# What three expert-weight loads wait for: a gather's landing, or the issue of two gathers

## The diff under test

GpSimd adds 1 to `s_pool` after the issue of the second of the first four gathers and again after the fourth, each time by a memset of one column of a new tile. `s_pool` stood at 7 before. SyncE starts the load of expert 17 once the count is 8, and those of experts 18 and 22 once it is 9. Before, it waited once, for the landing of the second gather, and then issued all three.

```diff
+        MARK = sb("MARK", [128, 2])
 ...
             pool.wait_ge(moved[b], use)
             for r in range(NEAR // 2):
                 gather_pair(r)
+                if r % 2 == 1:
+                    G.memset(MARK[:, r // 2:r // 2 + 1], 0.0).then_inc(s_pool, 1)
             pool.wait_ge(s_tidx, 1)
 ...
-            sp.wait_ge(sd_xg[1], 16)
-            for e in (17, 18, 22):
+            sp.wait_ge(s_pool, 8)
+            load_expert(17)
+            sp.wait_ge(s_pool, 9)
+            for e in (18, 22):
                 load_expert(e)
```

## The computation

```python
def _moe(x, sel, W1, W2):            # x: 1250 x 512, sel: two experts of each token
    ...
    buf = jnp.zeros((E, C, d), x.dtype).at[se, posc].add(xr)
    h = jax.nn.gelu(jnp.einsum('ecd,edf->ecf', buf, W1), approximate=False)
    y = jnp.einsum('ecf,efd->ecd', h, W2)
    out = y[se, posc] * keep[:, None].astype(x.dtype)
    return out.reshape(T, k, d)
...
x = x + expert_outputs.mean(axis=1)
```

## Baseline

| what | us |
|---|---|
| median of 3 executions | 546.79 (546.05 to 547.03) |
| profiled execution, its own time | 547.47 |
| its span in the profile | 545.6 |
| TensorE busy | 527.0 (97%) |
| VectorE busy | 346.7 (64%) |
| ScalarE busy | 254.9 (47%) |
| GpSimd busy | 89.8 (16%) |

### Its profile

How to read it: one execution, slowest core, us unless ns; L and a number is a source line. 1 busy time by engine, 2 the same in 40 slices (tenths; PEclk the granted TensorE clock), 3 DMA queues, 4 the chain that set the end, 5 groups by cost and what they waited for, 6 DMA issues and landing times.

```text
span 545.6 us, 8618 instructions
## 1 busy us (share of the span) xinstructions
PE 527.0 (97%) x2858; PEld 369.1 (68%) x2858; DVE 346.7 (64%) x985; ACT 254.9 (47%) x557; POOL 89.8 (16%) x119
## 2 busy tenths in 40 slices
PE   9899999999999999999999999997999999999896
PEld 7344544554599888899999999985555545454555
DVE  6979797889664655448886233497544444445667
ACT  4878586567455443046664211447434333434200
POOL 2304012000000000000000000004344444454200
PEclk9999999999999999999999999999999999999999
DMA  8600000000100009091008222987999999999978
GB/s 306 215 2 1 2 0 2 1 0 2 45 34 1 1 4 364 24 378 71 0 1 348 77 78 96 414 333 241 375 407 415 416 415 409 416 415 412 415 292 322
DMA packets 32426, 105.70 MB, mean 194 GB/s; under 512 B 4656, under 2 KB 10033, under 8 KB 25340
## 3 DMA queue, kind: packets, MB, share of 16 engines
q1 hardware_dynamic: 23852, 88.54, 41.9%
q0 software_dynamic: 4880, 9.78, 4.7%
q10 hardware_dynamic: 3648, 6.80, 3.4%
HBM read 93.48 MB, written 17.84 MB: 204 GB/s over the span
## 4 chain that ended last, share of the span: by engine, by line
PE 73%; DMA 14%; DVE 5%; issue 3%; SPq 2%; ACT 2%; DVEq 1%; POOL 0%; ACTq 0%; POOLq 0%
PE PS L540 8%; PE PS L539 8%; PE PS L541 8%; PE PS L628 6%; DMA BIG<-in_we 6%; PE PS L855 6%; PE PS L869 5%; PE PS L591 4%; PE PS L657 4%; PE PS L658 4%; PE PS L580 4%; DMA BIG<-xx_rows,TIDX 4%; PE PS L774 3%; PE PS L617 3%; DMA BIG<-y_rows 2%
## 5 line engine op out<-in xcount | busy, mean ns | idle before, releaser
L539 PE MATMUL PS<-ROUND 128*128 128x416 f32 (+3 forms) x232 | 83.9, 361 | 0.0
L540 PE MATMUL PS<-ROUND 128*128 128x416 f32 (+3 forms) x232 | 83.6, 360 | 0.0
L541 PE MATMUL PS<-ROUND 128*128 128x416 f32 (+3 forms) x232 | 83.4, 359 | 0.0
L869 PE MATMUL PS<-BIG 128*64 128x512 f32 x208 | 52.9, 592 | 0.2 <-DVE BIG L1295 0.2
L1109 DVE BATCH_NORM_STATS2 BST<-BIG 128x6 f32<-128x416 f32 (+1 forms) x36 | 20.7, 590 | 44.0 <-ACT BIG L1473 35.4
L539 PEld LDWEIGHTS PS<-ROUND 128*128 128x128 f32 (+1 forms) x232 | 43.5, 188 | 2.6
L541 PEld LDWEIGHTS PS<-ROUND 128*128 128x128 f32 (+1 forms) x232 | 43.5, 188 | 2.5
L540 PEld LDWEIGHTS PS<-ROUND 128*128 128x128 f32 (+1 forms) x232 | 43.5, 187 | 2.4
L657 PE MATMUL PS<-ROUND 128*128 128x416 f32 (+3 forms) x120 | 43.7, 364 | 0.0
L658 PE MATMUL PS<-ROUND 128*128 128x416 f32 (+3 forms) x120 | 42.2, 352 | 0.0
L989 DVE TENSOR_SCALAR BIG<-BIG 128x180 f16<-128x180 f16 (+20 forms) x157 | 42.2, 317 | 0.0
(11 more groups left out here) (276 smaller groups left out, 972.4 us busy)
## 6 DMA issues: line engine op xcount, KB each, us to landing
BIG<-in_we SPq DMA_DIRECT2D x46, 1024.0 KB, 20.6
BIG<-in_we SPq DMA_DIRECT2D x12, 512.0 KB, 13.7
y_rows<-KVB SPq DMA_DIRECT2D x19, 256.0 KB
BIG<-y_rows SPq DMA_DIRECT2D x9, 512.0 KB, 8.6
EXTRA<-in_we SPq DMA_DIRECT2D x4, 1024.0 KB, 19.4
XA<-in_we SPq DMA_DIRECT2D x4, 1024.0 KB, 14.8
BIG<-in_wqkvp SPq DMA_DIRECT2D x3, 1024.0 KB, 10.5
XA<-in_we SPq DMA_DIRECT2D x6, 512.0 KB, 26.3
```

The source lines that it names most:

```text
L539: mm(o, ah, bh, start=first, stop=False)
L540: mm(o, ah, bl, start=False, stop=False)
L541: return mm(o, al, bh, start=False, stop=last)
L869: ins = mm(PS[64 * j:64 * j + 64, b, :], HT[:, s, 128 * f2 + 64 * j:128 * f2 + 64 * j + 64], weights(2 * r + j, 1024 + 512 * f2, 512), sta ...
```

## A guess before measuring

The prediction took the DMA engines as the coming limit from some 382 us to the expert stage's end. Filled idle time, -1.3 us, less 0.2 us for gathers 3 and 4, gave about -1.1 us: 545.7 us, range 544.2 to 547.5.

## On the chip

Run time stayed within half a per cent, down by 0.19%.

The kernel with the change takes 545.62 us (median of 16 executions, 544.66 to 547.3), beside 546.87 us for the kernel before (16 executions, 546.05 to 548.77). The ratio is 0.9981, with a 95% interval of 0.9972 to 0.9989: a small gain, clear of the noise. The profiled execution took 545.63 us, its span is 543.8 us, 1.8 us less than before. A single profile moves by some tenths of a microsecond, so its differences say where time went, and the medians say how much.

What follows compares the result with a forecast made beforehand.

Steps and rivals of the forecast that it cites:

- the stage from 382 us on is limited by the DMA engines: From some 382 us to the expert stage's end, DMA is over 90% busy, so transfers that begin earlier end earlier.
- TensorE gets this back at the end: At the expert stage's end, the tail gives back no more than TensorE's waits for weights, 1.8 us.
- load 17 about 2 us earlier: On SyncE, load 17 is issued at 378.5 us, after the second gather's issue and a memset, instead of 380.6.
- the loads of experts 18 and 22 0.7 us later: On SyncE, loads 18 and 22 go out at about 381.4 us, after the fourth gather's issue, which costs little.
- 1.3 us of idle time as filled: Of 1.8 us idle DMA time in two 2 us stretches around load 17's issue, 1.3 us is filled.
- the 0.2 us taken off for the third and fourth gathers: At gathers 3 and 4, delay by the memsets and load 17 costs some 0.2 us of the gain.
- The largest of its chances: Whole kernel: 0.45 for faster by over 0.2%, beside 0.42 for within 0.2% and 0.13 for slower.
- The way to the other side: Load 17 shares engines with gathers 2 to 4, early pairs start 1.5 us late; 548.3 us. Slower by over 0.2%: 0.13.

## Looking back

### Why the prediction held, and the one term that missed

The kernel went from 546.87 to 545.62 us, where 545.7 was predicted. The main cause of the gain is the earlier start of a single load, that of expert 17, which used to wait for the second gather to land and now waits for its issue only. With that load alone moved, and the loads of experts 18 and 22 left waiting for the second gather's landing, the kernel took 545.62 us, the same as the full change. With those two loads alone moved it took 546.43 us, a ratio of 0.9997 (0.9988 to 1.0006) to the kernel before. Both have the change's two memsets, and so has a kernel with none of the loads moved, which took 546.33 us, a ratio of 0.9993 (0.9984 to 1.0002). So load 17 is worth 546.33 - 545.62 = 0.71 us with the other two loads in their old place, and 546.43 - 545.62 = 0.81 us with them in their new one. The other 0.4 to 0.5 us of the 1.25 lie between the kernel before and the two kernels with load 17 late; their intervals don't tell this from nothing, and whether the memsets have a part in it stays open.

Point by point:

- The prediction said that the stage from 382 us on is limited by the DMA engines, so that a stream which starts earlier ends earlier. That held. The engines' idle time at 378 to 382 us fell from 1.78 to 0.64 us, 1.14 us less. At the other end, from 516 to 522 us, the busy time of the stream fell from 2 x (1.01 + 0.86 + 0.11) = 3.96 us to 2 x (0.92 + 0.25) = 2.34 us, 1.6 us less. (The last of the three windows is left out after the change: its share of 0.22 all lies after 521 us, when the loads of the next step, issued from 520.31 us on, are under way.) Of these 1.6 us, some 0.3 us are likely the profile's own, since the first gather starts 0.30 us earlier in it. What was filled at the front came off at the end, some 140 us later.
- It said that TensorE gets this back at the end, by its waits for weights, 1.8 us in two waits, and no more than that. The profiles show this: the waits of 0.68 and 1.14 us are gone, and the last up product (the multiplication of a pair's rows by its up weights) starts 1.62 us earlier, though both kernels were level at 505 us.
- It put load 17 about 2 us earlier and the loads of experts 18 and 22 0.7 us later. Measured from the first gather's start, load 17 went out 1.95 us earlier and load 18 0.60 us later.
- It put 1.3 us of idle time as filled, and 1.14 us were; counted from the first gather's start, 1.0 us (a DMA share of 0.56 and 0.81 over 4 us).
- The term that missed is the 0.2 us taken off for the third and fourth gathers, which the memsets and load 17 were to delay. The memsets delay no gather: each lasts 0.12 us, and the four gathers start as far apart as before, 1.3 us from the second to the third and from the third to the fourth. And the fourth gather wasn't delayed but came in earlier: ScalarE, which had waited 2.54 us for its rows, found them there, because the loads of experts 18 and 22 now go out behind its issue (with those two loads alone moved, ScalarE didn't wait either; with load 17 alone moved it waited 2.15 us). The prediction had not looked at that wait at all. It was worth nothing here, as the runs show: with the fourth gather late again the gain stayed, and with it early by itself there was no gain clear of the noise. It let TensorE start the third pair of experts 0.87 us earlier, but this lead was gone by 443 us (up products at 442.81 us before and 442.79 after), when TensorE had waited 0.67 us for ScalarE.
- That 545.7 came within 0.1 us of the measured time is luck in part. The idle time filled was put 0.2 to 0.3 us too high, and the 0.2 us taken off for the gathers made up for that. The gain of 1.25 us also holds the 0.4 to 0.5 us that no run ascribes to a load. The largest of its chances, 0.45 for faster by over 0.2%, stays undecided: the ratio is 0.9981, with an interval of 0.9972 to 0.9989.
- The way to the other side, early pairs that start late by 1.5 us because load 17 takes a share of the engines from the gathers, didn't occur. The first three up products started at 380.14, 383.54 and 389.14 us; before the change, at 380.31, 383.71 and 390.01.

Why the load can be brought forward at no price can be told from the same profile of the kernel before. While load 17 waited for the second gather to land (378 to 380 us), the DMA engines were busy for 0.40 of the time: the loads stood still for a transfer that left most of the engines' time unused.

### What to carry to other kernels

Where a stage is limited by transfers to its end, look for idle DMA time just ahead of it: here a load that filled 1.0 to 1.14 us of it was worth 0.7 to 0.8 us of the kernel's time, and the waits for data that the last consumers show (1.8 us) are a bound to look up first. A wait for a landing that only keeps a load out of a gather's way can be a wait for the gather's issue instead. An early start that the trace shows at the front of a long stage need not be worth anything: only a part of the change run alone told that the fourth gather's 2.5 us were free. And two profiles can be shifted against each other ahead of the change, here by 0.30 us, so their times are best counted from an event that the change doesn't touch.

### What the runs showed of the hardware

A gather of 256 KB that is issued beside large loads can take much longer than one issued a few microseconds before: in the kernel before, the fourth gather took 8.9 us from issue to landing with the loads of experts 17, 18 and 22 (3 MB) issued within 3.1 us of its start, and the first gather took 3.2 us. The Trainium skill, "DMA: Bandwidth & Descriptors", section "Issuing engines are not separate DMA queues", says that transfers of SyncE, ScalarE and GpSimd run on the same 16 engines and interleave. These traces agree in that SyncE's loads hold up a gather of GpSimd: the fourth gather was in by 385.91 and 386.06 us in the two kernels where the loads of experts 18 and 22 go out behind its issue (the change, and the kernel with those two loads alone moved), and ScalarE got its rows at 387.56 us or later in the four where that of expert 18 goes out before that issue has ended.

The granted TensorE clock fell to 0.50, the lower of its two levels (1.2 GHz), from 375 to 378 us in the profile after, where the profile before has 1.00. The fall begins ahead of the first memset (377.83 us). Just ahead of it TensorE had been busy for 1.07 of 2 us (372 to 374 us; 0.80 of 2 us in the profile before, where the clock stayed), so these rows don't tell why. Timeline of TensorE, first before, then after:

```profile
375.51 2.11 PE L821 MATMUL PS<-BIG,TRIB 128*128 128x512 bf16 x9
378.96 0.63 PE L845 MATMUL PS<-CST,BIG 128*128 128x128 f32 x4 [1.34 <-DMA BIG<-xx_rows,TIDX]
```

```profile
375.57 3.41 PE L822 MATMUL PS<-BIG,TRIB 128*128 128x512 bf16 x9
378.82 0.60 PE L846 MATMUL PS<-CST,BIG 128*128 128x128 f32 x4
```

The nine matmuls took 3.41 instead of 2.11 us, and it cost nothing: before, TensorE then stood idle for 1.34 us until the first gather landed. The kernel with the memsets alone shows such a fall too, the one with the loads of experts 18 and 22 alone moved doesn't, and they take 546.33 and 546.43 us, so it isn't the source of the gain.
